# Attention and a feed-forward layer on eight cores: weight loads moved to ScalarE's queue, projections one head further ahead, first steps of x and the values reordered

## The chip, the cores and the metric

One Trainium2 chip, all 8 of its cores, one program started once. Two cores work on one of four sequences. The metric is the device time of the slowest core in microseconds (us); lower is better. Engines are called as in the profile: PE is TensorE (PEld its weight loads), ACT ScalarE, DVE VectorE, POOL GpSimd, SP SyncE.

## The reference

x has the shape (4, 512, 1024), in float32:

```python
x = x + layernorm(attention(layernorm(x)))       # 32 heads of 32, causal, ALiBi bias, biases b_qkv and b_out
x = x + layernorm(ffn(layernorm(x)))             # ffn: (silu(x @ w_gate.T * s_gate) * (x @ w_up.T * s_up)) @ w_down.T * s_down
```

with w_qkv of 3072 x 1024, w_out of 1024 x 1024, and integer weights w_gate, w_up (2752 x 1024) and w_down (1024 x 2752). Keys and values are needed for all 512 tokens of a sequence, queries for a core's own tokens only.

## The kernel before

**Work of a core.** Tokens are held in four tiles of 128 (TT), in an order in which tiles 0 and 3 are the core's own (OWN), so that each core has two query tiles, 256 tokens, with 256 and 512 keys (WIDTH). All matmuls run on values rounded to fp32r. A float32 operand is split into a high and a low part, `hi` and `lo` = value - hi, and a product takes three passes: hi*hi, lo*hi, hi*lo (PASSES). In short: one float32 weight tile is loaded as `raw`, and its high part goes to another buffer, while the low part is written over the raw one.

**Engines.** The five engines run programs of their own, in the order written in `build`, and meet only at semaphores. Every transfer is issued by SyncE (`sp`), one after the other: a wait in that program holds back everything behind it.

**Start, lines 239 to 309 (SyncE), 442 to 462 (TensorE), 881 to 910 (VectorE).** Tile by tile, VectorE computes mean and variance (`statistics`), GpSimd the inverse root (`inverse_roots`), VectorE normalizes (`normalize`, L855), TensorE transposes (`transpose_x`, L442), ScalarE copies the high part (`x_high`, L664) and VectorE makes the low part (`low_rows`, L868). `values(half, t, ...)` (L409) projects token tile t to the values of 16 heads (a half, 512 columns) in 24 matmuls; half 0 is done ahead of the first head, half 1 is spread over heads 4 to 15. The banks of half 0's values are copied to `v_st` by ScalarE (`values_high`, L669) and VectorE (`values_low`, L882). The order of TensorE before head 0 is: transposes of tile t+1 in the middle of tile t's values for t = 0 to 2, queries and keys of group 0, values of tile 3, first three quarters of group 1's queries and keys.

**Queries and keys.** Heads are in 8 groups of four. A group g has two items, 2g (queries) and 2g+1 (keys), each 128 rows of w_qkv. An item's way is: SyncE loads 512 KB into `w_raw`, a ring of three (`load_wqk`, L258); GpSimd splits the weights (`split_wqk`, L1128 and L1130); TensorE runs 24 matmuls (`queries_keys`, L433); ScalarE copies the bank with bias to `qk_f` (`queries_keys_out`, L678); GpSimd splits that (`split_qk`, L1139 and L1141) ; SyncE writes both parts to DRAM (the spill, L274 and L276) and reads them back in three pieces as a stack of 96 partitions (the gather, L286), in which hi, hi and lo of the keys face hi, lo and hi of the queries, with two more rows for the bias. `stack(item)` holds these waits and transfers of SyncE.

**The loop of heads.** For m = 0 to 34, TensorE does: scores of head m (L526, one matmul per own tile, into `s_bank`), half of the fill, transposes of the probabilities of head m-1 (L534), the other half of the fill, and the products with the values of head m-2 (L555). VectorE adds the mask and takes the maximum (`biased`, L955), ScalarE takes the exponential (L715), then copies the transposed high part (L722), VectorE makes the low part (L977); of head m-3, ScalarE copies sums (L703, L707) and VectorE adds (L970). The fill of step m is 12 matmuls of queries and keys, QK_LEAD = 7 heads ahead, in m = 4 to 15 also 8 matmuls of the second half's values, and from head 25 on part of the projection with w_out (L471, L479, `ahead`).

The other engines follow these leads. The copy of an item stands at m where `(m + QK_LEAD) // ITEM_STEPS - 1 == item` and m is odd. In SyncE's program each such step is `stack(item)`, then the load of item + 3; then come, in heads 16 to 23, one load of w_out each (L329, 512 KB), which must wait for the last of the values. The value weights of the second half (`load_wv(1, ...)`) go out in two pairs: one ahead of item 2's stack, one behind item 3's. They overwrite those of the first half, so that they wait for `v_done`. GpSimd makes their high part in heads 0 and 2 (L1164), ahead of `split_qk` of that step, and VectorE the low part in heads 2 to 5 (L877).

**Behind the heads.** The rest of the projection, 28 matmuls that keep the array in use, two layer norms, and 22 tiles of the feed-forward layer (L608, L630), whose weights SyncE loads.

## Time and profile before

| | |
|---|---|
| three runs, us | 395.59 (median), 391.99, 397.83 |
| profiled execution, its span on the slowest core, us | 395.5 |
| span of the fastest core (core 3), us | 383.9 |
| TensorE busy on the slowest core | 351.5 us, 89% |
| VectorE, ScalarE, GpSimd busy | 65%, 53%, 32% |

The profile is of one execution and shows core 6, the slowest, unless another is named. A line of a timeline merges equal instructions (x8) and gives their first start and their length together; the brackets hold the idle time of the engine before them and what ended it ("issue" is nothing that the profile shows, "<-DMA ..." a transfer). Names with q (SPq) are the part of an engine that issues transfers. Matmuls overlap by their latency, so their rate is read from one start to the next. The granted clock is given as a share of 2.4 GHz.

### The profile page before, as it was taken

Reading aid. Unit: us, or ns where it says so; the run is one execution under the profiler, and the core shown is the slowest. Engines: PE = TensorE matmul, PEld = TensorE weight load, DVE = VectorE, ACT = ScalarE, POOL = GpSimd, SP = SyncE. Lnnn points to the kernel's source line nnn. Section 1 sums busy time; section 2 is a strip of 40 time slices with the busy share of each in tenths; the row PEclk is TensorE's granted clock in tenths of the full one; section 3 lists DMA queues with packets and bytes.
Section 4 is the critical chain, followed back from the end, with each engine's and each line's share of the span. In section 5 each row is a group of like instructions: output and inputs, shape, how many; then the busy total and the mean of one; then the engine's idle time right before and its main releaser. Section 6 shows DMA issues by size and latency. Waiting matters only on the chain.

```text
span 395.5 us, 6128 instructions; the slowest of 8 cores (383.9 to 395.5 us)
## 1 busy us (share of the span) xinstructions
PE 351.5 (89%) x2148; PEld 307.3 (78%) x2148; DVE 257.7 (65%) x473; ACT 208.0 (53%) x359; POOL 128.0 (32%) x111
## 2 busy tenths in 40 slices
PE   1699979499999999897699979799999999999980
PEld 1488869388898889786577858599999999999950
DVE  4694026448557567868368767999977777777353
ACT  1532025436464566666377846468676567654311
POOL 0738647165455353558274700400000000000002
PEclk9999999889999999999699999989999999999995
DMA  6930775846426364776759050999999788610003
GB/s 171 353 121 2 191 190 206 228 133 186 123 63 193 102 165 147 204 206 194 240 158 304 29 161 0 283 319 338 342 340 348 287 302 291 232 32 2 1 0 110
DMA packets 27131, 72.15 MB, mean 182 GB/s; under 512 B 5477, under 2 KB 10741, under 8 KB 24406
## 3 DMA queue, kind: packets, MB, share of 16 engines
q1 hardware_dynamic: 27098, 71.73, 58.3%
q8 instruction: 18, 0.29, 0.3%
q14 instruction: 15, 0.12, 0.1%
HBM read 64.38 MB, written 7.42 MB: 182 GB/s over the span
## 4 chain that ended last, share of the span: by engine, by line
PE 64%; DVE 10%; DMA 8%; issue 8%; ACT 4%; POOL 3%; SPq 1%; DVEq 0%; ACTq 0%; POOLq 0%
PE bank L608 22%; PE bank L630 10%; PE bank L433 10%; PE bank L409 9%; PE bank L555 5%; DMA w_raw<-in_w_qk 3%; PE bank L534 3%; DVE probs L955 3%; PE bank L479 2%; DMA wv_raw<-in_w_v 2%; ACT pt_hi L722 2%; PE bank L526 2%; DVE bn L840 2%; DMA qk_dram<-qk_parts 1%; DMA k_stack<-qk_dram 1%
## 5 line engine op out<-in xcount | busy, mean ns | idle before, releaser
L977 DVE TENSOR_TENSOR pt_lo<-bank,pt_hi 128x256 fp32r<-128x256 f32 x64 | 35.6, 558 | 39.5 <-ACT pt_hi L722 38.3
L1101 POOL TENSOR_TENSOR rstd<-var_eps,neg_half 128x1 f32<-128x1 f32 x10 | 5.5, 549 | 158.5 <-DVE var_eps L843 158.5
L715 ACT ACTIVATE probs<-probs,neg_max 128x256 f32<-128x256 f32 x64 | 38.1, 613 | 28.3 <-DVE neg_max L955 26.4
L921 DVE TENSOR_REDUCE w_max<-gu_raw 128x1 f32<-128x1024 int32 (+1 forms) x44 | 51.9, 1184 | 0.0
L608 PE MATMUL bank<-yt_hi,gu_hi 128*128 128x256 f32 (+1 forms) x352 | 50.1, 286 | 0.7 <-ACT yt_hi L751 0.7
L608 PE MATMUL bank<-yt_lo,gu_hi 128*128 128x256 f32 (+1 forms) x352 | 50.1, 286 | 0.0
L608 PEld LDWEIGHTS bank<-yt_hi,gu_hi 128*128 128x128 f32 (+1 forms) x352 | 47.1, 192 | 2.5 <-ACT yt_hi L751 0.9
L955 DVE CUSTOM_DVE_ANT_0 probs<-bank,mask 128x256 f32<-128x256 f32 x64 | 33.1, 551 | 23.3 <-PE bank L526 22.1
L608 PEld LDWEIGHTS bank<-yt_lo,gu_hi 128*128 128x128 f32 (+1 forms) x352 | 46.0, 193 | 0.0
L739 ACT ACTIVATE gu_hi<-gu_raw 128x1024 fp32r<-128x1024 int32 (+1 forms) x44 | 44.9, 1029 | 0.0
L1130 POOL TENSOR_TENSOR w_lo<-w_raw,w_hi 128x1024 fp32r<-128x1024 f32 x16 | 39.3, 2457 | 1.3
L555 PE MATMUL bank<-pt_hi,v_st 128*96 128x256 f32 x128 | 32.0, 283 | 4.5 <-DVE o_t L970 4.4
L630 PE MATMUL bank<-wd_hi,h_hi 128*128 128x512 f32 x88 | 35.2, 400 | 0.0
L630 PE MATMUL bank<-wd_hi,h_lo 128*128 128x512 f32 x88 | 34.6, 393 | 0.0
L722 ACT ACTIVATE pt_hi<-bank 128x256 fp32r<-128x256 f32 x64 | 29.0, 484 | 10.1 <-PE bank L534 9.2
L555 PE MATMUL bank<-pt_lo,v_st 128*96 128x256 f32 x128 | 31.5, 280 | 0.0
L763 ACT ACTIVATE silu_g<-bank,scale_gu 128x256 f32<-128x256 f32 (+1 forms) x22 | 10.4, 473 | 39.3 <-PE bank L608 39.3
L1031 DVE SCALAR_TENSOR_TENSOR h_f<-bank,scale_gu,silu_g 128x256 f32<-128x256 f32 (+1 forms) x22 | 10.6, 481 | 29.8 <-ACT silu_g L763 29.8
L526 PE MATMUL bank<-k_stack,q_stack 98*128 98x256 f32 x64 | 17.6, 357 | 13.5 <-issue 11.5
L703 ACT ACTIVATE av_lo<-bank 32x256 f32<-32x256 f32 x32 | 12.0, 376 | 32.9 <-PE bank L555 32.5
L433 PE MATMUL bank<-xt_lo,w_hi 128*128 128x512 f32 (+1 forms) x128 | 28.8, 352 | 0.0
L433 PE MATMUL bank<-xt_hi,w_lo 128*128 128x512 f32 (+1 forms) x128 | 28.7, 352 | 0.0
(96 smaller groups left out, 720.7 us busy)
## 6 DMA issues: line engine op xcount, KB each, us to landing
gu_raw<-in_w_gu SPq DMA_DIRECT2D x21, 1024.0 KB, 9.9
wd_raw<-in_w_down SPq DMA_DIRECT2D x21, 512.0 KB, 11.0
w_raw<-in_w_qk SPq DMA_DIRECT2D x16, 512.0 KB, 6.5
k_stack<-qk_dram SPq DMA_DIRECT2D x24, 256.0 KB, 5.6
wv_raw<-in_w_v SPq DMA_DIRECT2D x8, 512.0 KB, 8.7
qk_dram<-qk_parts SPq DMA_DIRECT2D x16, 256.0 KB, 2.6
wo_raw<-in_w_out SPq DMA_DIRECT2D x8, 512.0 KB, 7.7
q_stack<-qk_dram SPq DMA_DIRECT2D x24, 128.0 KB
```

Of the source, the lines that this page charges most:

```text
L409: mm = nc.tensor.matmul(dst[:], xs[:, c, t * P:(t + 1) * P], ws[:, c, :], start=(r == 0), stop=(r == VP - 1))
L433: mm = nc.tensor.matmul(dst, ws[:, c, :], src, start=(r == 0), stop=(r == PASSES * KC - 1))
L555: mm = nc.tensor.matmul(av_bank[0:3 * HD, 0:QW].rearrange("p (t q) -> p t q", q=P), v_st[half][:, kb, hv // 2, parts, :].rearrange("p a d ...
L608: mm = nc.tensor.matmul(dst, ws[:, w, c, 0:rows], ys[:, c, :], start=(k == 0 and c == 0), stop=(k == len(passes) - 1 and c == KC - 1))
L630: mm = nc.tensor.matmul(o_bank[t][n][:], hs[0:count, t * P:(t + 1) * P], ws[0:count, n * N:(n + 1) * N], start=(j == 0 and k == 0), stop=( ...
L715: nc.scalar.activation(pr, pr, ACT.Exp, bias=neg_max[:, m % 2, i:i + 1], scale=-1.0).then_inc(exp_done, 1)
L722: nc.scalar.activation(pt_hi[n % 2][:, PT_START[i]:PT_START[i] + WIDTH[i] // P, :], tr_bank[i][:, 0:WIDTH[i]].rearrange("p (j q) -> p j q" ...
L739: nc.scalar.activation(gu_hi[j % GU_RING][:, w, :, 0:rows], gu_raw[n][:, w, :, 0:rows], ACT.Copy).then_inc(gu_hi_ready, 1)
L921: nc.vector.tensor_reduce(top, src, AX.XY if w < 2 else AX.X, ALU.max, apply_absolute_value=True).then_inc(seen, 1)
L955: nc.vector.tensor_tensor_reduce(out=probs[m % 2][:, at], in0=s_bank[i][:, 0:WIDTH[i]], in1=mask[:, at], scale=1.0, scalar=3e38, op0=ALU.a ...
L977: nc.vector.tensor_tensor(pt_lo[n % 2][at], tr_bank[i][:, 0:WIDTH[i]].rearrange("p (j q) -> p j q", q=P), pt_hi[n % 2][at].bitcast(F32), A ...
L1130: nc.gpsimd.tensor_tensor(w_lo[n][:], w_raw[n][:], w_hi[n][:].bitcast(F32), ALU.subtract).then_inc(w_lo_ready[n], 1)
```

## The change

- SyncE's program keeps all loads up to `bias_qk` and the constants, then only `stack(item)` for the 16 items in order, and the small load of the bias row behind item 11.
- ScalarE's program issues the other loads of w_raw (13, each behind its copy of an item, or behind the exponentials and copies of the head), the second half's value weights (two loads behind the copy of tile 3's values, two in head 0), and the eight of w_out (heads 16 to 23).
- QK_LEAD is 8. Copies and splits of an item now stand at even m, four heads ahead of the group's first head. Group 1's queries and keys are projected whole before head 0.
- TensorE's order before head 0: transposes 0; values 0 first half; transposes 1; values 0 second half; values 1 first half; transposes 2; values 1 second half; transposes 3; queries and keys 0; values 2; queries and keys 1; values 3. VectorE's low part of tile 2's values moves behind the loop.
- ScalarE copies x's tile 0 behind the first weight split and no longer behind the second.
- VectorE fills a tile of zeros (`blank`), on which TensorE runs 12 matmuls first. The fills of ones in `v_st` move from VectorE to GpSimd.
- w_v is laid out so that each load of 512 KB is one block of DRAM.

```diff
 ITEM_STEPS = HPG // 2
-QK_LEAD = 7
+QK_LEAD = 8
 QK_DONE = HEADS - QK_LEAD
...
 KEEP_WARM = 28
+WARM_UP = 12
 EPS = 1e-5
...
         o_sum = [sb(f"o_sum{n}", [P, QW], F32) for n in range(2)]
+        blank = sb("blank", [P, N], F32R, at=cursor[0])
         o_hi = sb("o_hi", [P, KC, QW], F32R)
...
         zeros_ready = sem("zeros_ready")
+        blank_ready, ones_set = sem("blank_ready"), sem("ones_set")
         const_ready, ones_ready, chain = sem("const_ready"), sem("ones_ready"), sem("chain")
...
-                wait(sp, qk_done, n - RING + 1)
-                sp.dma_start(w_raw[n % RING][:], w_qk[n // 2, n % 2]).then_inc(w_loaded[n % RING], 16)
-            def load_wv(half, first, last):
-                wait(sp, v_done, half * TT)
+                sp.dma_start(w_raw[n][:], w_qk[n // 2, n % 2]).then_inc(w_loaded[n], 16)
+            def load_wv(first, last):
                 for k in range(first, last):
-                    sp.dma_start(wv_raw[:, 2 * k:2 * k + 2, :], w_v[half, :, 2 * k:2 * k + 2, :]).then_inc(wv_loaded[k], 16)
+                    sp.dma_start(wv_raw[:, 2 * k:2 * k + 2, :], w_v[0, k]).then_inc(wv_loaded[k], 16)
...
             sp.dma_start(ident[:], ident_in).then_inc(ident_loaded, 16)
-            load_wv(0, 0, KC // 4)
+            load_wv(0, KC // 4)
             for t in range(1, TT):
...
                 if t == 1:
-                    load_wv(0, KC // 4, KC // 2)
+                    load_wv(KC // 4, KC // 2)
             for n in range(RING):
...
                              k_rows_dram).then_inc(rows_k, 16)
-            for item in range(RING):
-                if item == RING - 1:
-                    load_wv(1, 0, KC // 4)
-                load_wqk(item + RING)
+            for item in range(2 * GROUPS):
                 stack(item)
-            for m in range(HEADS):
-                item = (m + QK_LEAD) // ITEM_STEPS - 1
-                if m % ITEM_STEPS == 1 and item < 2 * GROUPS:
-                    stack(item)
-                    if m == 1:
-                        load_wv(1, KC // 4, KC // 2)
-                    if item + RING < 2 * GROUPS:
-                        load_wqk(item + RING)
-                c = m - (V2_FIRST + TT * VP // V2_STEP)
-                if 0 <= c < KC:
-                    sp.wait_ge(v_done, 2 * TT)
-                    sp.dma_start(wo_raw[:, c, :], w_out[:, c, :]).then_inc(wo_loaded[c], 16)
-                if m == VHEADS + 2:
+                if item == GROUPS + RING:
...
         def _(pe):
+            pe.wait_ge(blank_ready, 1)
+            for _ in range(WARM_UP):
+                nc.tensor.matmul(proj_bank[0][:], blank[:, 0:P], blank[:], start=True, stop=True)
             pe.wait_ge(ident_loaded, 16)
...
+            cut = VP // 2
             transpose_x(0)
-            for t in range(TT - 1):
-                wait(pe, v_lo_ready, t - 1)
-                cut = VP // 2
-                values(0, t, 0, cut, v1_banks[t % 2])
-                transpose_x(t + 1)
-                values(0, t, cut, VP, v1_banks[t % 2])
+            values(0, 0, 0, cut, v1_banks[0])
+            transpose_x(1)
+            values(0, 0, cut, VP, v1_banks[0])
+            values(0, 1, 0, cut, v1_banks[1])
+            transpose_x(2)
+            values(0, 1, cut, VP, v1_banks[1])
+            transpose_x(3)
             pe.wait_ge(xt_hi_ready, 2 * TT)
...
             queries_keys(0, 0, QK)
-            wait(pe, v_lo_ready, TT - 2)
-            values(0, TT - 1, 0, VP, v1_banks[(TT - 1) % 2])
-            queries_keys(1, 0, QK_LEAD * QK_STEP - QK)
+            pe.wait_ge(v_lo_ready, 1)
+            values(0, 2, 0, VP, v1_banks[0])
+            queries_keys(1, 0, QK)
+            pe.wait_ge(v_lo_ready, 2)
+            values(0, 3, 0, VP, v1_banks[1])
             pe.wait_ge(rows_k, 32)
...
                         pe.wait_ge(zeros_ready, 4)
+                        pe.wait_ge(ones_set, 2)
...
-            for k in range(KC // 2):
+            def load_wqk(n):
+                if n < 2 * GROUPS:
+                    act.wait_ge(qk_done, n - RING + 1)
+                    act.dma_start(w_raw[n % RING][:], w_qk[n // 2, n % 2]).then_inc(w_loaded[n % RING], 16)
+            def load_wv(first, last):
+                act.wait_ge(v_done, TT)
+                for k in range(first, last):
+                    act.dma_start(wv_raw[:, 2 * k:2 * k + 2, :], w_v[1, k]).then_inc(wv_loaded[k], 16)
+            split_wv(0)
+            x_high(0)
+            for k in range(1, KC // 2):
                 split_wv(k)
-                if k == 1:
-                    x_high(0)
-            for t in range(TT):
-                if t >= 1:
-                    x_high(t)
-                    values_high(0, t - 1)
+            x_high(1)
+            values_high(0, 0)
+            x_high(2)
+            values_high(0, 1)
+            x_high(3)
             act.wait_ge(const_ready, 2)
...
                 queries_keys_out(item)
-            values_high(0, TT - 1)
-            queries_keys_out(2)
+                load_wqk(item + RING)
+            values_high(0, 2)
+            for item in range(2, 4):
+                queries_keys_out(item)
+                load_wqk(item + RING)
+            values_high(0, 3)
+            load_wv(0, KC // 4)
...
                 item = (m + QK_LEAD) // ITEM_STEPS - 1
-                if m % ITEM_STEPS == 1 and item < 2 * GROUPS:
+                if m % ITEM_STEPS == 0 and QK_LEAD // ITEM_STEPS <= item < 2 * GROUPS:
                     queries_keys_out(item)
...
                                              ACT.Copy).then_inc(pt_hi_ready, 1)
+                if m == 0:
+                    load_wv(KC // 4, KC // 2)
+                if m % ITEM_STEPS == 0 and QK_LEAD // ITEM_STEPS <= item < 2 * GROUPS:
+                    load_wqk(item + RING)
                 v = (m - V2_FIRST) * V2_STEP
...
                     values_high(1, v // VP)
+                c = m - (V2_FIRST + TT * VP // V2_STEP)
+                if 0 <= c < KC:
+                    act.wait_ge(v_done, 2 * TT)
+                    act.dma_start(wo_raw[:, c, :], w_out[:, c, :]).then_inc(wo_loaded[c], 16)
                 c = m - QK_DONE + WO_EARLY
...
+            nc.vector.memset(blank[:].bitcast(F32), 0.0).then_inc(blank_ready, 1)
             nc.vector.memset(neg_half[:], -0.5).then_inc(const_ready, 1)
...
             normalize(x_in[0], x_in[0], norm, xn_ready)
-            for half in range(2):
-                nc.vector.memset(v_st[half][:, :, :, 2, :].bitcast(F32), 1.0).then_inc(ones_ready, 1)
             for t in range(TT):
...
                     low_wv(KC // 2 - 1)
-                if t >= 1:
+                if 1 <= t < TT - 1:
                     values_low(0, t - 1)
...
             nc.vector.tensor_scalar(bias_qk[:, 0:GROUPS], bias_qk[:, 0:GROUPS], -SCALE, None, ALU.mult).then_inc(const_ready, 1)
-            values_low(0, TT - 1)
-            dve.wait_ge(ones_ready, 2)
+            for t in range(2, TT):
+                values_low(0, t)
...
                     nc.vector.memset(w_max[:], 0.0).then_inc(ones_ready, 1)
-                    dve.wait_ge(ones_ready, 3)
+                    dve.wait_ge(ones_ready, 1)
             low_outputs(GROUPS - 1, slice(0, P), 0)
...
+            for half in range(2):
+                nc.gpsimd.memset(v_st[half][:, :, :, 2, :].bitcast(F32), 1.0).then_inc(ones_set, 1)
             pool.wait_ge(const_ready, 1)
...
                 split_wqk(item)
-            for item in range(RING):
+            for item in range(RING + 1):
                 split_qk(item)
-                if item < RING - 1:
-                    split_wqk(RING + item)
+                if item >= 1:
+                    split_wqk(item - 1 + RING)
...
                 item = (m + QK_LEAD) // ITEM_STEPS - 1
-                if m % ITEM_STEPS == 1:
+                if m % ITEM_STEPS == 0 and item >= QK_LEAD // ITEM_STEPS:
                     if item < 2 * GROUPS:
...
         "w_qk": lay(w_qkv[:2 * DIM].reshape(2, GROUPS, P, KC, P).transpose(1, 0, 4, 3, 2)),
-        "w_v": lay(w_qkv[2 * DIM:].reshape(2, N, KC, P).transpose(0, 3, 2, 1)),
+        "w_v": lay(w_qkv[2 * DIM:].reshape(2, N, KC // 2, 2, P).transpose(0, 2, 4, 3, 1)),
         "b_qk": lay(b_qkv[:2 * DIM].reshape(2 * GROUPS, P).T),
...
```

## Rows read from the trace of the kernel before

**Rows 1.** The page's first line: span, instructions, spread over the cores.

```profile
span 395.5 us, 6128 instructions; the slowest of 8 cores (383.9 to 395.5 us)
```

**Rows 2.** Timeline of TensorE, core 6, scores: start us, us, what [idle before <-releaser].

```profile
56.98 0.59 PE L526 MATMUL bank<-k_stack,q_stack 98*128 98x256 f32 x2 [2.01 <-DMA k_stack<-qk_dram]
...
76.55 0.98 PE L526 MATMUL bank<-k_stack,q_stack 98*128 98x256 f32 x2 [5.05 <-issue]
...
150.21 0.51 PE L526 MATMUL bank<-k_stack,q_stack 98*128 98x256 f32 x2
...
167.81 0.59 PE L526 MATMUL bank<-k_stack,q_stack 98*128 98x256 f32 x2 [1.19 <-issue]
...
191.22 0.98 PE L526 MATMUL bank<-k_stack,q_stack 98*128 98x256 f32 x2 [5.25 <-issue]
...
224.67 0.51 PE L526 MATMUL bank<-k_stack,q_stack 98*128 98x256 f32 x2
```

**Rows 3.** Timeline of TensorE, core 3, scores of heads 4 and 16.

```profile
72.78 0.58 PE L526 MATMUL bank<-k_stack,q_stack 98*128 98x256 f32 x2 [2.65 <-issue]
...
143.53 0.51 PE L526 MATMUL bank<-k_stack,q_stack 98*128 98x256 f32 x2
```

**Rows 4.** Busy time by stretch: us, engines' busy us (count), then granted clock, DMA share, GB/s.

```profile
76.50:78.00 1.50, 1.45 (x4) 1.29 (x5) 0.86 (x3) 0.39 (x1) 0.18 (x1) 0.50 1.03 412
...
191.20:193.00 1.80, 1.78 (x5) 1.51 (x6) 1.16 (x5) 0.54 (x2) 0.00 (x0) 0.50 1.00 389
```

**Rows 5.** Waits of SyncE's queue: us in total, times, longest us.

```profile
SPq L273 <- POOL qk_parts L1139: 58.6, 10, 8.9
```

**Rows 6.** Timeline of SyncE's queue, spill and gather of group 6's keys.

```profile
174.23 0.92 SPq L329 DMA_DIRECT2D wo_raw<-in_w_out  x2
...
176.39 0.39 SPq L276 DMA_DIRECT2D qk_dram<-qk_parts  x1
183.76 1.27 SPq L286 DMA_DIRECT2D k_stack<-qk_dram  x3
```

**Rows 7.** Timelines of GpSimd and VectorE before head 0.

```profile
15.77 0.55 POOL L1101 TENSOR_TENSOR rstd<-var_eps,neg_half 128x1 f32<-128x1 f32 x1
...
27.90 3.08 DVE L855 TENSOR_SCALAR x_in<-x_in,mean_var,rstd 128x512 f32<-128x512 f32 x2
...
33.03 1.29 DVE L868 TENSOR_TENSOR xt_lo<-bank,xt_hi 128x512 fp32r<-128x512 f32 x2 [1.45 <-ACT xt_hi L664]
```

**Rows 8.** Timeline of TensorE before head 0.

```profile
29.04 1.98 PE L409 MATMUL bank<-wv_hi,xt_hi 128*128 128x512 f32 x8
...
35.41 1.11 PE L433 MATMUL bank<-xt_hi,w_hi 128*128 128x256 f32 x8
...
43.75 1.98 PE L409 MATMUL bank<-wv_hi,xt_hi 128*128 128x512 f32 x8
...
53.90 1.07 PE L433 MATMUL bank<-xt_lo,w_hi 128*128 128x512 f32 x4
```

**Rows 9.** Tile of the value weights: issues (ns min/median/max) and landing.

```profile
L264 SPq DMA_DIRECT2D wv_raw<-in_w_v x8: 430/432/1542, 2.1 to 70.2; - x8
...
DMA to landing us min/median/max: 7.8/8.7/11.3
```

**Rows 10.** Timeline of GpSimd, during head 4: split of queries, then w_hi.

```profile
80.10 0.40 POOL L1139 TENSOR_SCALAR qk_parts<-qk_f 128x256 fp32r<-128x256 f32 x1
...
81.28 1.04 POOL L1128 TENSOR_SCALAR w_hi<-w_raw 128x1024 fp32r<-128x1024 f32 x1
```

**Rows 11.** Timeline of ScalarE, copy of group 6's keys.

```profile
173.62 0.69 ACT L678 ACTIVATE qk_f<-bank,bias_qk 128x512 f32<-128x512 f32 x1
```

**Rows 12.** Page, DMA issues: count, KB each, us from issue to landing.

```profile
qk_dram<-qk_parts SPq DMA_DIRECT2D x16, 256.0 KB, 2.6
```

**Rows 13.** Busy time by stretch, two heads with queries, and heads 26 to 30.

```profile
154.94:161.75 6.81, 6.81 (x58) 6.72 (x57) 4.51 (x14) 5.95 (x13) 4.88 (x4) 1.00 0.21 79
203.02:224.67 21.65, 20.55 (x124) 16.64 (x122) 16.75 (x41) 18.18 (x35) 13.47 (x7) 1.00 0.64 187
```


## The prediction

> **What bounds the kernel now.** I read the page's first line, then the waits of TensorE, then its timeline. The cores' spans go from 383.9 to 395.5 us [rows 1]: a wide spread for cores that execute the same instructions, so something irregular costs up to 11.6 us. The timeline shows where. The reader is to see one pair of score matmuls (L526) for each head, with the idle time before it in brackets [rows 2]. Call T(m) the start of head m's scores. On core 6, the slowest, T(0)=56.98 after 2.01 us of idle time, T(4)=76.55 after 5.05, T(20)=167.81 after 1.19, T(24)=191.22 after 5.25, T(31)=224.67. Heads 0, 4, 20 and 24 are the first of their groups of four: the scores wait there for the stacked queries and keys. On core 3, whose span is the 383.9, T(4) is 72.78 [rows 3]. Behind head 31 there are 395.5-224.67=170.8 us.
>
> The two long waits also cost what follows them: the granted clock was 0.50 there, 1.2 GHz [rows 4]. Why the stacks are late is seen in SyncE's queue. It waited 58.6 us for GpSimd's split of queries and keys [rows 5], and the weight loads stand in the same queue: at 174.23 two loads of w_out go out, the second spill of a group's keys right behind them at 176.39, and the gather of that spill can be issued only at 183.76, 7.4 us later [rows 6].
>
> The sum goes by the profiled execution: its span is 395.5 us and the middle run is 395.59, so I count nothing around the span.
>
> **Step 1, the start.** VectorE's two fills of ones move to GpSimd, which has nothing else then; VectorE gets one fill of 128x512. Twelve matmuls on zeros run before the identity's transposes, while TensorE would be idle; at half the pace of step 2's 0.232 us they take 5.6 us. ScalarE copies x's first tile one weight split earlier, which helps VectorE by that split, 1.1 us. But the inverse root for x's second tile stands in GpSimd's queue behind two low weight parts, and it begins at 15.77 [rows 7] because these end then, not because of VectorE. They begin as before. So I count the whole step as 0, between -1.1 and +1.1 (the latter if the warm-up matmuls hold up the first transpose). The other layout of w_v moves the same 512 KB per load: 0.
>
> **Step 2, the projections before head 0.** Now the queries begin at 35.41, behind tile 2's values, whose second half covers the copies of x's tile 3. After the change tile 3 is transposed right behind tile 1's values, which end at 29.04, where tile 2's next part begins now, and the queries stand directly behind these transposes [rows 8]. Tile 3 is normalized only at 27.90+3.08=30.98 [rows 7]. Then VectorE has the low parts of tile 1's values and of x's tile 3 to make; the latter take 1.29 us for two of 512 columns, so the former, one of 512, takes 0.65, and the queries wait for the last of them: 32.9. (The transposes and ScalarE's copy run beside the first.) TensorE has 0.9 us of work from 29.04 to 32.9, so 3.0 us are new idle time. All else only changes places. Queries and keys of a group took 43.75-35.41=8.34 us for 24 matmuls of 256 columns and 24 of 512, worth 36 of 512: 0.232 each. The lead of 8 puts 12 more key matmuls here, 2.8 us. TensorE's end of this part, now 54.97, becomes 54.97+2.8+3.0=60.8. Idle time in pieces may halve the clock (0 to 2 us); it didn't after the 2.01 us before head 0, so I take 0.4, the lower part: 61.2. The first stack is there by then, for its keys are complete 8.3 us behind 32.9, at 41.2, and the longest chain I know (step 5) takes 17.6. So T(0)=61.2 against 56.98: **+4.2**.
>
> **Step 3, heads 0 to 3.** The fill has the same matmuls (12 on keys of group 1 become 12 of group 2), so 71.50-56.98=14.5 us, T(4)=75.7 if nothing waits. Group 1's stack has 19 us from its keys' copy, and the wait of 5.05 goes. What is late next: the values of tile 3 now come last, so the value weights of the second half can be loaded only from about 61.8. ScalarE issues two of them there and two at about 64.5. A load took 7.8/8.7/11.3 us (least, median, most) [rows 9]; with 9 the second pair is there at 73.5. GpSimd takes them in order: the last copy ends by 74.6, the split of queries takes 1.2, the copy w_hi for group 3's queries 1.04 [rows 10]: 76.8. TensorE wants it at 76.05, a head earlier than with a lead of 7. **A wait of 1.0** (0 to 4), T(4)=76.7. Now it is 76.55: up to here nothing is gained but that the long idle time is gone.
>
> **Step 4, heads 4 to 15.** With the half clock core 6 took 150.21-76.55=73.7 us; core 3, which had waited 2.65 only, took 143.53-72.78=70.75 [rows 3]. TensorE is dense here, so one issue of 0.43 us on ScalarE every second head (what SyncE's issues took at the least and in the median, [rows 9]) is covered by it. T(16)=76.7+70.75=147.5.
>
> **Step 5, heads 16 to 23.** 191.22-150.21=41.0; without 1.19 and 5.25 it is 34.6. The chain from ScalarE's copy of group 6's keys (173.62, [rows 11]) to the scores (191.22) took 17.6 us, of which 7.4 are the spill behind two w_out loads; a spill takes 2.6 in the median [rows 12], and with that the chain is 13. The time for it grows from three heads to four, two of 3.4 us and two of 5.2, less 0.9 to the copy: 16.3. So the waits go. The Trainium skill (DMA: Bandwidth & Descriptors, Queues, rings and completion order) says that each DMA engine takes turns between the queues it has work for, by which a spill in SyncE's queue doesn't stand behind ScalarE's weights; before has a single queue, so no run here shows it yet. ScalarE gets 8 issues for w_out and 2 for w_raw. In two heads with queries to project it was busy 5.95 of 6.81 us [rows 13]: 0.43 free per head for an issue of 0.43. I take 0.2 for each of the four such heads, 0.8 in all (0 to 7: ten issues of the 1.54 us of the longest, less what is free). T(24)=147.5+34.6+0.8=182.9.
>
> **Step 6, heads 24 to 31.** These took 224.67-191.22=33.5 us, with 2.8 us of key matmuls that now stand in step 2: 30.7. The five heads from 203.02 took 4.33 each, with VectorE busy 16.75 and ScalarE 18.18 of 21.65 [rows 13]; seven of these are 30.3. I take 30.5, T(31)=213.4. The 170.8 us behind it have the same instructions: **384.2 us**, 11.3 less than 395.5.
>
> **Rivals.** *The value weights are late* (step 3). For it: landings go up to 11.3, and GpSimd's queue is in order. Then 64.5+11.3=75.8, with two copies 77.9, split and w_hi 80.1: a wait of 4 us, and the half clock again (73.7-70.75=2.9): 384.2-1+4+2.9=**390.1**. Against it: SyncE's queue no longer adds loads of its own there.
>
> *The DMA engines are shared, and landings stay long.* The Trainium skill (DMA: Bandwidth & Descriptors, Issuing engines are not separate DMA queues) says that issuing from several engines saves only the time of issuing. As a mechanism of this kernel: the chain stays at 17.6 us, against 16.3 for groups 5 and 6 and four heads of 4.33 less 0.9, 16.4, for group 7: 1.3+1.3+1.2=3.8, so 388.0, and with the half clock after one of them **391**. For it: landings of 11.3 us for 512 KB show a crowd that no order of issue removes. Against: loads now go out one per head.
>
> *ScalarE becomes the bound.* It issues 21 loads in and next to the loop of heads, and each holds back an exponential or a copy that TensorE or VectorE waits for. From (395.5-383.4)/21=0.58 us per issue on the path on, the kernel is slower than before; at 0.8 it is 383.4+16.8=**400**. For it: the 1.54 us. Against: in heads 4 to 15 TensorE has far more to do than ScalarE.
>
> *It doesn't do what it says*: the stacks are late because of GpSimd's splits and not of the order in SyncE's queue, and both waits stay: about **395**. Against: the 7.4 us from spill to gather.
>
> **How the numbers follow.** Forecast 0.58, late value weights 0.17, shared engines 0.17, ScalarE 0.05, no effect 0.03. Predicted: 384.2. The range is 379 (nothing waits, nothing on ScalarE, no half clock: 384.2-0.4-1-0.8=382, and 3 for runs that differ) to 393 (either middle rival, and 2 more). 2% is about what a measurement can tell from no change; it lies at 387.7. Faster by over 2%: the forecast and a part of the rivals with short waits, 0.62. Within 2%: 0.34. Slower by over 2%, above 403.5: 0.04.
>
> **What would show it.** Right: T(0) near 61, no idle time over 2 us before heads 4, 20 and 24, no clock of 0.50 behind head 0, T(16)-T(4) near 70.8, the cores within 6 us, gathers issued within 4 us of their spill. Wrong: idle time before head 4's first query matmul that GpSimd's w_hi ends (first rival), ScalarE busy throughout heads 16 to 23 (third), T(31) above 218, or other than 170.8 us behind it.

## The result, and the profile after

The changed kernel took 399.03 us (median of 4 runs) against 396.13 for the kernel before: ratio 1.0129 [1.0073 to 1.0186], 1.3% slower. The chip has a slower state that some executions fall into, so every ratio and interval here compares fast executions alone, while the medians are of all (the traces of `queue_wv`, `queue_w_raw`, `lead_and_order_before`, `v3_first_synce` and `v3_first_w_out_synce` are of slow ones). The prediction of 384.2 us and its range of 379 to 393 were wrong. The page of the changed kernel begins with (before: [rows 1])

```profile
span 398.8 us, 6153 instructions; the slowest of 8 cores (383.5 to 398.8 us)
```

The cores lie 15.3 us apart, where the forecast wanted 6. Core 6 is the slowest again. Its score matmuls on the timeline of TensorE (now L514; before: [rows 2]) are, for heads 0, 4, 5, 16, 20, 24 and 31:

```profile
64.18 0.59 PE L514 MATMUL bank<-k_stack,q_stack 98*128 98x256 f32 x2 [1.46 <-issue]
...
78.70 0.58 PE L514 MATMUL bank<-k_stack,q_stack 98*128 98x256 f32 x2 [0.65 <-issue]
...
89.63 0.52 PE L514 MATMUL bank<-k_stack,q_stack 98*128 98x256 f32 x2
...
155.04 0.51 PE L514 MATMUL bank<-k_stack,q_stack 98*128 98x256 f32 x2
...
178.14 0.98 PE L514 MATMUL bank<-k_stack,q_stack 98*128 98x256 f32 x2 [5.82 <-issue]
...
196.64 0.51 PE L514 MATMUL bank<-k_stack,q_stack 98*128 98x256 f32 x2
...
228.29 0.51 PE L514 MATMUL bank<-k_stack,q_stack 98*128 98x256 f32 x2
```

The waits of 5 us before heads 4 and 24 are gone, and two others came: head 0 starts 7.2 us later than before, and head 20 waits 5.82 (before 1.19). Head 4 takes 10.9 us. This is how the other cores read as well: head 0 at 61.6 to 67.2 (before 55.2 to 58.2) with a wait of 1.46 on all eight; head 4 takes 10 us or more on seven (before 6.6 to 9.5); head 20 waits 3.0, 6.6 and 5.8 on cores 1, 2 and 6. Against the forecast, core 6 lost 3.0 us up to head 0, 0 in heads 0 to 3, 4.6 in heads 4 to 15, 6.2 in heads 16 to 23, 1.1 behind them, and won 0.3 in the rest: 384.2+3.0+4.6+6.2+1.1-0.3=398.8. The time is that of the slowest core; in the mean over the cores the span of the profiled execution is 392.0 us (before 391.2).

**Head 20.** The timeline of SyncE's queue at the spill and gather of group 5's keys (before, for group 6: [rows 6]), and the two loads of ScalarE's queue just ahead of it:

```profile
156.97 0.34 ACTq L674 DMA_DIRECT2D w_raw<-in_w_qk  x1
157.34 0.45 ACTq L743 DMA_DIRECT2D wo_raw<-in_w_out  x1
...
157.50 0.34 SPq L273 DMA_DIRECT2D qk_dram<-qk_parts  x1
158.83 0.34 SPq L275 DMA_DIRECT2D qk_dram<-qk_parts  x1
165.37 1.37 SPq L285 DMA_DIRECT2D k_stack<-qk_dram  x3
```

In the kernel before, the same spill and gather, with the last weight load issued 9 us earlier, read:

```profile
158.72 0.33 SPq L276 DMA_DIRECT2D qk_dram<-qk_parts  x1
160.05 1.68 SPq L286 DMA_DIRECT2D k_stack<-qk_dram  x3
```

After the change no weight load stands in SyncE's queue, and yet the gather goes out 6.5 us behind the second spill (before 1.3); the forecast wanted 4 at most. Two loads of 512 KB were issued 0.5 and 0.2 us ahead of the first spill. More follow at 161.26, 165.34 and 165.75, the last two beside the gather. The tile of the stacked keys, from 160 to 180 us, says how long its three transfers took:

```profile
DMA to landing us min/median/max: 6.3/9.9/11.6
```

and the queues between 156 and 178 us (packets, MB, share of the 16 DMA engines' time; q1 is SyncE's queue, q10 ScalarE's):

```profile
q10 hardware_dynamic: 829, 3.04, 47.9%
q1 hardware_dynamic: 956, 1.53, 31.8%
```

The weights have more of the DMA engines' time than the transfers that TensorE waits for. The gather took 5.4/6.1/6.3 us before. The other cores say which loads matter: all eight issue two loads just ahead of the spill, and it lands in 4.9 to 7.9 us (before 2.0 to 2.8). But on cores 0, 3, 5 and 7 the whole gather is issued 1.1 to 1.3 us ahead of the next load and lands in 3.4 to 7.2 us, without a wait; on cores 2 and 6 the next load is issued with its first piece, and its pieces take 6.3 to 12.4 us; on cores 1 and 4 only the third piece meets it, and takes 9.9 and 8.1.

**Head 4.** GpSimd's timeline around the start of head 4 (before: [rows 10]):

```profile
68.36 1.06 POOL L1181 TENSOR_SCALAR wv_hi<-wv_raw 128x1024 fp32r<-128x1024 f32 x1 [4.81 <-DMA wv_raw<-in_w_v]
70.39 1.05 POOL L1181 TENSOR_SCALAR wv_hi<-wv_raw 128x1024 fp32r<-128x1024 f32 x1 [0.97 <-DMA wv_raw<-in_w_v]
76.95 1.05 POOL L1181 TENSOR_SCALAR wv_hi<-wv_raw 128x1024 fp32r<-128x1024 f32 x1 [5.51 <-DMA wv_raw<-in_w_v]
78.90 1.07 POOL L1181 TENSOR_SCALAR wv_hi<-wv_raw 128x1024 fp32r<-128x1024 f32 x1 [0.90 <-DMA wv_raw<-in_w_v]
79.94 0.41 POOL L1154 TENSOR_SCALAR qk_parts<-qk_f 128x256 fp32r<-128x256 f32 x1
...
81.12 1.05 POOL L1143 TENSOR_SCALAR w_hi<-w_raw 128x1024 fp32r<-128x1024 f32 x1
```

The four value-weight loads took 5.5/9.2/12.8 us to land (least, median, most; before, for all eight, 7.8/8.7/11.3 [rows 9]). TensorE's first query matmul of head 4 waits for that w_hi, and its clock falls to the lower level (busy PE, granted clock, DMA share, GB/s; before: [rows 4]):

```profile
82.31 1.62 PE L417 MATMUL bank<-xt_hi,w_hi 128*128 128x256 f32 x6 [3.02 <-POOL w_hi L1143]
```

```profile
80.00:82.00 2.00, 0.00 (x0) 0.65 0.19 66
82.00:84.00 2.00, 1.69 (x7) 0.50 0.56 162
```

**Head 0.** The first difference stands in TensorE's timeline at tile 1's transposes and first values:

```profile
18.31 1.97 PE L426 MATMUL bank<-ident,x_in 128*128 128x128 f32 x8 [1.23 <-DVE x_in L871]
...
24.00 1.98 PE L393 MATMUL bank<-wv_hi,xt_hi 128*128 128x512 f32 x8
```

and before:

```profile
19.00 1.11 PE L442 MATMUL bank<-ident,x_in 128*128 128x128 f32 x8 [0.83 <-DVE x_in L855]
...
22.71 1.98 PE L409 MATMUL bank<-wv_hi,xt_hi 128*128 128x512 f32 x8
```

The transposes start earlier, but the stretch takes 5.7 us instead of 3.7, and tile 1's values are 1.3 us late. Around tile 3's transposes (before: [rows 8]):

```profile
28.53 1.97 PE L393 MATMUL bank<-wv_lo,xt_hi 128*128 128x512 f32 x8
31.72 0.63 PE L426 MATMUL bank<-ident,x_in 128*128 128x128 f32 x4 [1.22 <-DVE x_in L871]
32.81 0.65 PE L426 MATMUL bank<-ident,x_in 128*128 128x128 f32 x4 [0.46 <-DVE x_in L871]
34.92 0.83 PE L417 MATMUL bank<-xt_hi,w_hi 128*128 128x256 f32 x5 [1.46 <-ACT xt_hi L653]
```

The queries start at 34.92 (forecast 32.9), because VectorE normalizes tile 3 later than before [rows 7]:

```profile
29.20 3.55 DVE L871 TENSOR_SCALAR x_in<-x_in,mean_var,rstd 128x512 f32<-128x512 f32 x2
```

At the other end, tile 3's values are the last thing in front of the scores, and the scores wait for their copies, ScalarE's and behind it VectorE's low part: ScalarE's starts at 62.76, when the last matmul of the values ends.

```profile
62.76 0.60 ACT L658 ACTIVATE v_st<-bank 128x512 fp32r<-128x512 f32 x1 [4.75 <-PE bank L393]
62.76 0.87 ACTq L680 DMA_DIRECT2D wv_raw<-in_w_v  x2
```

The second line shows one thing more: ScalarE's queue issues two loads in 0.87 us while ScalarE itself copies. In the whole execution ScalarE was busy 208.4 us, before 208.0.

### The profile page after: what moved, and what is told of

Its sections match the earlier page's. It is cut to its first block, busy times and chain, and to the rows that moved or that the text cites. A ratio compares the mean times of both kernels' runs of the same rounds, so it can differ in the third digit from the quotient of the medians.

```text
span 398.8 us, 6153 instructions; the slowest of 8 cores (383.5 to 398.8 us)
## 1 busy us (share of the span) xinstructions
PE 359.4 (90%) x2160; PEld 312.3 (78%) x2160; DVE 258.7 (65%) x472; ACT 208.4 (52%) x359; POOL 129.1 (32%) x113
## 4 chain that ended last, share of the span: by engine, by line
PE 67%; DVE 10%; issue 9%; POOL 5%; ACT 4%; DMA 2%; SPq 0%; ACTq 0%; DVEq 0%; POOLq 0%
PE bank L597 22%; PE bank L417 13%; PE bank L619 10%; PE bank L393 9%; PE bank L544 5%; PE bank L522 3%; PE bank L467 2%; DVE probs L970 2%; ACT pt_hi L729 2%; DMA wv_raw<-in_w_v 2%; DVE x_in L871 2%; PE bank L514 2%; DVE bn L856 1%; POOL wv_lo L1138 1%; POOL wv_hi L1181 1%
## 5 line engine op out<-in xcount | busy, mean ns | idle before, releaser
L597 PE MATMUL bank<-yt_hi,gu_hi 128*128 128x256 f32 (+1 forms) x352 | 50.9, 289 | 0.7 <-ACT yt_hi L767 0.7
L970 DVE CUSTOM_DVE_ANT_0 probs<-bank,mask 128x256 f32<-128x256 f32 x64 | 33.0, 552 | 10.8 <-PE bank L514 10.7
L1145 POOL TENSOR_TENSOR w_lo<-w_raw,w_hi 128x1024 fp32r<-128x1024 f32 x16 | 38.4, 2401 | 1.3
L729 ACT ACTIVATE pt_hi<-bank 128x256 fp32r<-128x256 f32 x64 | 29.0, 486 | 12.1 <-PE bank L522 11.3
L417 PE MATMUL bank<-xt_hi,w_hi 128*128 128x512 f32 (+1 forms) x128 | 29.7, 363 | 4.5 <-POOL w_hi L1143 3.0
L779 ACT ACTIVATE silu_g<-bank,scale_gu 128x256 f32<-128x256 f32 (+1 forms) x22 | 10.5, 476 | 41.8 <-PE bank L597 41.8
L522 PE MATMUL bank<-ident,probs 128*128 128x128 f32 x192 | 29.0, 283 | 1.3 <-DVE pt_lo L992 0.9
L522 PEld LDWEIGHTS bank<-ident,probs 128*128 128x128 f32 x192 | 23.7, 145 | 6.2 <-issue 3.3
```

The lines of the kernel that those rows point to most:

```text
L417: mm = nc.tensor.matmul(dst, ws[:, c, :], src, start=(r == 0), stop=(r == PASSES * KC - 1))
L522: tr = nc.tensor.transpose(tr_bank[i][:, j * P:(j + 1) * P], probs[(m - 1) % 2][:, START[i] + j * P:START[i] + (j + 1) * P], ident[:])
L597: mm = nc.tensor.matmul(dst, ws[:, w, c, 0:rows], ys[:, c, :], start=(k == 0 and c == 0), stop=(k == len(passes) - 1 and c == KC - 1))
L729: nc.scalar.activation(pt_hi[n % 2][:, PT_START[i]:PT_START[i] + WIDTH[i] // P, :], tr_bank[i][:, 0:WIDTH[i]].rearrange("p (j q) -> p j q" ...
L970: nc.vector.tensor_tensor_reduce(out=probs[m % 2][:, at], in0=s_bank[i][:, 0:WIDTH[i]], in1=mask[:, at], scale=1.0, scalar=3e38, op0=ALU.a ...
L1145: nc.gpsimd.tensor_tensor(w_lo[n][:], w_raw[n][:], w_hi[n][:].bitcast(F32), ALU.subtract).then_inc(w_lo_ready[n], 1)
```

## The experiments

Each kernel was timed against the kernel before on the same chip; chips differ from group to group, so experiments are compared by their ratios. "Waits" are the idle times in front of a group's first scores, on the cores of the profiled execution.

### The first steps: values of tile 3 first, no warm-up, the order of before

`v3_first` (ScalarE's copies and value-weight loads move alike):

```diff
             values(0, 2, 0, VP, v1_banks[0])
-            queries_keys(1, 0, QK)
             pe.wait_ge(v_lo_ready, 2)
             values(0, 3, 0, VP, v1_banks[1])
+            queries_keys(1, 0, QK)
```

> Theory 1: the loss before head 8 comes from tile 3's values standing last ahead of head 0: their copy costs 1.46 us before head 0, and the value weights of the second half are late, so that GpSimd's w_hi stalls head 4 (3.0 us, and 2.7 at half clock). With these values ahead of group 1's queries and keys I expect no wait before head 0 (T(0) 1.3 us earlier in relation to the other terms), T(5)-T(4) at 5.3 to 7 us on nearly all cores instead of 10 to 12, and the run 4 to 7 us below the changed kernel. Rival, the start alone matters (half clock after the warm-up, tile 3 transposed without cover): then T(5)-T(4) stays above 9 and the run gains under 2 us.

398.5 us, 1.0108 [1.0073, 1.0143], not the 4 to 7 us of gain expected. The wait at head 0 went on all cores (head 0 at 59.6 to 63.2), and head 4 took 5.3 to 8.0 us, since the value weights go out and land earlier (on core 6 the first pair at 54.91 instead of 62.76). But head 4 then waited 2.8 to 5.4 us and head 20 5.2 to 6.0 on three cores. What the two places gained went into the new wait in front of head 4: head 5 starts at 87.6 us in the mean over the cores, in the changed kernel at 88.5.

`no_warm_up` (`WARM_UP = 0`):

> Theory 2: the twelve matmuls on zeros raise the clock early and it falls again in the idle time before 12 us, so that the values of tile 0 and the transposes of tile 1 run at half clock up to 22 us. Without them I expect tile 1's values (first matmul) to begin near 22.7 us instead of 24.0, T(0) 1 to 2 us earlier and the run 1 to 1.5 us below the changed kernel. Rival, the 1.2 us are due to other things (the later copy of x, the landing of the weights): no difference beyond 0.3 us.

400.48 us, 1.0135 [1.0094, 1.0176]: nothing gained, as the rival had it. Tile 1's values start at 23.96 on core 6, with the warm-up at 24.00.

`old_order` (TensorE, ScalarE and VectorE take the first steps in the order of before; loads and lead as changed):

> The first steps of TensorE, ScalarE and VectorE in the order of the kernel before (tile 3 transposed inside tile 2's values, tile 3's values ahead of group 1), with the lead of 8 and the loads in ScalarE's queue. Theory 1 in full: T(0) near 59 to 60 (12 key matmuls more than before, 2.8 us), no wait at head 4, and 6 to 9 us below the changed kernel, so about 1% faster than the kernel before. If the order costs nothing and only the queues do, it stays within 2 us of the changed kernel.

396.73 us, 1.0025 [0.9993, 1.0057]: the order of the first steps costs about 1.0% of the time, most of the loss of 1.3%. The forecast of this run, 6 to 9 us below the changed kernel and 1% faster than the kernel before, was still too high. Head 0 at 58.5 to 64.0, with a wait of 1.4 to 5.8 for its stack, head 4 took 5.3 us on six cores; head 20 still waited 4.3 to 6.5 on three.

### Which loads, and where

`loads_in_synce` (the loads before head 1 stay with ScalarE):

```diff
                     stack(item)
...
+                        sp.wait_ge(qk_done, item + 1)
+                        sp.dma_start(w_raw[item % RING][:], w_qk[(item + RING) // 2, (item + RING) % 2]).then_inc(w_loaded[item % RING], 16)
...
+                    sp.wait_ge(v_done, 2 * TT)
+                    sp.dma_start(wo_raw[:, c, :], w_out[:, c, :]).then_inc(wo_loaded[c], 16)
```

> The loop's loads of w_raw and w_out go out from SyncE again, each behind its step's stack; the loads before head 1 stay with ScalarE. Theory 3: the waits before head 20 (3.0 to 6.6 us on three cores) come from ScalarE's loads being served beside the spills and gathers of groups 4 to 6, which before were ahead of the loads in one queue: with the loads behind them I expect no wait over 1.5 us before head 20 and T(24)-T(16) near 35 on all cores, 2 to 4 us below the changed kernel. Rival, the queue of SyncE was what made the stacks late and the DMA engines are full either way: waits before heads 20 and 24 as large or larger (2 to 5 us each), and the run the same or slower.

397.93 us, 1.0061 [1.003, 1.0092]. No wait at head 20 on any core, 1.8 at most at head 24, but one of 0.4 to 2.8 at head 28 on seven cores, where the changed kernel has none. Head 4 still took 9 to 10.8 us on seven cores.

`w_out_in_synce` (only w_out's loads, behind the stacks):

> The changed kernel with the w_out loads alone back in SyncE's queue behind the stacks; w_raw's loads stay in ScalarE's. If the bytes of w_out beside w_raw are what crowds the gather of head 20's stack: no wait over 1.5 us before head 20 on any core, as with both moved back, and 397.5 to 398.5 us. If the w_raw loads alone do it (each is issued by ScalarE just as the spill's own item is done): waits of 4 us or more before head 20 on two or more cores stay, 398 to 399.5 us.

No wait at head 20 on any core, so in the changed kernel it was w_out's loads that made it. On core 6 its gather goes out at 164.17 and the w_out loads right behind it at 165.48, and the stacked keys' transfers land in

```profile
DMA to landing us min/median/max: 4.9/5.8/6.4
```

against 6.3/9.9/11.6. The time was a miss all the same: 401.78 us, 1.0185 [1.0124, 1.0246]. Head 24 waited 3.6 and 2.7 us on two cores; why the time came out above the expected 397.5 to 398.5 stays open.

Then the same question from the other side: the kernel before, lead 7 and first steps untouched, with nothing but the queue of the loads changed, and with the queue the moment at which each goes out. `queue_only` moves all three groups of loads, `queue_w_raw`, `queue_wv` and `queue_w_out` the one that they name. In ScalarE's program:

```diff
                 queries_keys_out(item)
+                load_wqk(item + RING)
             values_high(0, TT - 1)
+            load_wv(0, KC // 4)
             queries_keys_out(2)
...
+                if m == 1:
+                    load_wv(KC // 4, KC // 2)
+                if m % ITEM_STEPS == 1 and item < 2 * GROUPS:
+                    load_wqk(item + RING)
...
+                    act.wait_ge(v_done, 2 * TT)
+                    act.dma_start(wo_raw[:, c, :], w_out[:, c, :]).then_inc(wo_loaded[c], 16)
```

> The kernel before (lead of 7 heads, its own first steps, its own layout) with nothing but the loads moved to ScalarE's queue: w_raw from the fourth item, the second half of the value weights, w_out. Theory A (loads in their own queue lengthen spills and gathers): waits of 4 to 8 us before head 20 on three or more cores and before head 24, since the lead of 7 heads leaves 2.8 us less room; 397 to 402 us, ratio 1.005 to 1.015. Rival (as forecast: without loads ahead of it a spill goes out at once and the stacks come earlier): no wait over 2 us before heads 20 and 24, 391 to 394 us.

> The kernel before with nothing but w_raw's loads (from the fourth item) moved to ScalarE's queue. queue_only lost 20 us; this asks for w_raw's part of it. If SyncE's queue had held these loads back behind the gathers: waits before heads 0 and 4 grow by 1 to 3 us each, none over 3 us before head 20, 397 to 400 us. If w_raw's loads are harmless in their own queue: 394 to 396 us, waits as before.

> The kernel before with nothing but the value weights' second half moved to ScalarE's queue. Theory: its first half, 1 MB issued as tile 3's values end, runs beside the spill and gather of head 0's stack, which nothing hides with a lead of 7 heads: a wait of 4 to 8 us before head 0 on six or more cores, about as long before head 4, none over 3 us before head 20, 400 to 404 us. Rival: the step of head 4 gets 3 us shorter since the value weights come earlier, and pays for it: 394 to 397 us.

> The kernel before with nothing but w_out's loads moved to ScalarE's queue. Theory: they run beside the spill and gather of heads 20 and 24: waits of 4 to 8 us before head 20 (0 to 2.6 before), nothing changes before head 17, 399 to 402 us. Rival (w_raw's loads in the same queue were needed to crowd the gather, since SyncE holds those back here): waits before heads 20 and 24 within 1.5 us of before's, 394 to 396.5 us.

| kernel | us | ratio | waits at head 0 | head 4 | head 20 |
|---|---|---|---|---|---|
| before (profile) | 395.5 | 1 | 0.3 to 2.7 | 2.5 to 5.9 | 0 to 2.6 |
| queue_w_raw | 397.75 | 1.0051 [1.0017, 1.0086] | 0.8 to 3.2 | 2.6 to 7.5 | 1.7 to 4.5 |
| queue_wv | 403.89 | 1.0203 [1.0155, 1.025] | 3.3 to 8.7 | 1.9 to 7.6 | 0 to 2.4 |
| queue_w_out | 399.91 | 1.0147 [1.0092, 1.0203] | 0 to 2.6 | 1.2 to 4.8 | 2.3 to 8.5 |
| queue_only | 415.16 | 1.055 [1.0486, 1.0614] | 4.0 to 9.3 | 6.2 to 8.7 | 4.0 to 9.9 |

The queue alone costs 5.5%, four times the whole change, and each group costs in its own place: the value weights at head 0, w_out at head 20, w_raw a little of both (1.7 to 4.5 us at head 20, where the expectation for it allowed 3). The parts add up to 4.0%; together they are worse. `queue_only` was expected at 1.005 to 1.015.

### Ahead of the gather, or beside it?

`queue_wv_later` is `queue_wv` with one line moved:

```diff
-            load_wv(0, KC // 4)
             queries_keys_out(2)
+            load_wv(0, KC // 4)
```

> As queue_wv, but ScalarE issues the first half of the value weights' second half behind the copy of the next item's queries instead of ahead of it, at about 52.5 us instead of 49.6, so behind the issue of head 0's gather (50.2 to 51.5) and even 1 us later than SyncE issued it in the kernel before (51.5). Theory (loads in a queue of their own run beside a gather, at its cost): head 0 still waits 4 to 8 us on most cores and k_stack's first three transfers land in 7 us or more; 399 to 404 us. Rival (it was that they came ahead of the gather, and took their turn before it): the wait at head 0 falls to before's 0.3 to 2.7 us, 394 to 396.5 us.

399.96 us, 1.0134 [1.0048, 1.0221]. Here my theory fell, and the rival held for head 0, though not for the time (394 to 396.5): the wait at head 0 was 0 to 2.0 us on seven cores. Core 2 shows it best. In `queue_wv` the two loads are 1 us ahead of the gather of head 0's keys (timeline, and behind it the landing of the gather's three transfers):

```profile
49.71 0.94 ACTq L681 DMA_DIRECT2D wv_raw<-in_w_v  x2
50.74 2.85 SPq L286 DMA_DIRECT2D k_stack<-qk_dram  x3
...
63.39 0.98 PE L522 MATMUL bank<-k_stack,q_stack 98*128 98x256 f32 x2 [8.10 <-DMA k_stack<-qk_dram]
```

```profile
DMA to landing us min/median/max: 8.5/9.8/10.5
```

and in `queue_wv_later` 3 us behind it:

```profile
51.17 1.27 SPq L286 DMA_DIRECT2D k_stack<-qk_dram  x3
...
54.20 0.87 ACTq L681 DMA_DIRECT2D wv_raw<-in_w_v  x2
...
57.17 0.59 PE L522 MATMUL bank<-k_stack,q_stack 98*128 98x256 f32 x2 [0.26 <-DMA k_stack<-qk_dram]
```

```profile
DMA to landing us min/median/max: 3.5/4.5/5.0
```

In the kernel before, SyncE issued them 1.3 us behind the start of that gather, which landed in 4.1/5.1/6.2. The cores that seem not to fit show it piece by piece. In `queue_wv` the wait was shortest (3.3 us) on core 5, where the loads went out between the gather's pieces:

```profile
48.83 1.29 SPq L286 DMA_DIRECT2D k_stack<-qk_dram  x3
49.54 0.87 ACTq L681 DMA_DIRECT2D wv_raw<-in_w_v  x2
```

```profile
DMA to landing us min/median/max: 3.0/4.6/8.5
```

The two pieces issued ahead of the loads (48.83, 49.19) landed in 3.0 and 4.6 us, the one behind them (49.81) in 8.5. In `queue_wv_later` the eighth core, core 4, waited 6.5 us: its gather went out late, at 51.82, the loads came at 52.69 beside its third piece (52.66), and that piece took 9.1 us, the two ahead 3.5 and 4.0. So 1 MB issued 1 us ahead of a gather, though in another queue, adds 4.7 us to its landing (9.8-5.1); the same 1 MB issued behind it adds none. At the 215 to 252 GB/s that core 0's DMA engines moved from 56 to 62 us in `queue_wv`, 1 MB is 4.2 to 4.9 us. The total stayed slow, it seems, because the same thing now happened one step on (read from the trace, not tested by an edit): the second pair of loads went out at 61.42 on core 5, ahead of the spill at 64.69, and the gather followed at 72.03, 6.0 us behind that spill's second part (2.2 us in the kernel before), and head 4 waited 8.9 us there, 2.0 to 7.7 on the others.

### The lead, and versions that put the parts together

`lead_and_order_before`: lead 8, order of before, the smaller edits, and all loads in SyncE's queue. `order_before_synce`: the same, but the value weights and the w_raw loads of the four items ahead of head 0 stay with ScalarE.

> The changed kernel with the first steps in the order of before and with every weight load in SyncE's queue again (each pair of w_raw loads and the value weights' second half ahead of a stack, as before, w_out behind the stacks' spills); the lead of 8 heads, the warm-up matmuls and the value weights' layout stay. Theory A (in a queue of their own the loads run beside spills and gathers and lengthen them; lead 8 by itself is good): no wait over 1.5 us before head 0 or head 20 on any core, head 0 begins at 57.5 to 61 (some 3 us behind before, for 12 key matmuls more), 393 to 395.5 us, ratio 0.994 to 1.000. Theory B (the lead of 8 is what costs, since it delays head 0 and what hangs on it): 397 or more, head 0 at 60 or later and not made good by head 20.

> As lead_and_order_before (first steps in the order of before, w_raw and w_out loaded by SyncE behind the stacks, lead of 8 heads), but the value weights' second half stays in ScalarE's queue. If the late value weights were that run's loss: the step of head 4 falls from 12 to 13 us to 5.3 to 7, TensorE's clock is not at 0.50 behind head 4, no wait before head 20, and it is as fast as v3_first_synce, 391 to 394 us, unless their bytes beside head 0's stack make head 0 wait (2 to 5 us, as in old_order): then 394 to 396. If the lead itself costs: 397 to 398.5, with head 4's step unchanged.

397.89 us, 1.0074 [1.0039, 1.0108], against 393.97 us, 0.9975 [0.9942, 1.0009]. With SyncE the value weights' second pair goes out at 71.01 on core 6, behind the gather of group 1's keys, w_hi is late by 4.9 us and head 4 takes 12.0 to 13.2 us on all cores. With ScalarE it takes 5.2 to 5.3 on seven, though head 0 waits 1.4 to 6.5. So for the value weights the other queue seems to pay, once the lead is 8: there SyncE's order held back what was urgent. They weren't moved alone, so part of the gain may be w_raw's.

`v3_first_synce` (`v3_first` and `loads_in_synce` together), `v3_first_w_out_synce` (only w_out's loads back), and `v3_first_synce_cold` (no warm-up matmuls):

> The changed kernel with tile 3's values ahead of group 1's queries and keys, and w_raw's and w_out's loads of the heads' stretch back in SyncE's queue behind the stacks. If the two losses add (each edit alone took 0.2 and 0.7 per cent off the loss of 1.3 per cent): no wait before heads 0 and 20, step of head 4 at 8 us or less, 396 to 397.5 us, ratio 1.000 to 1.005. If the time saved before head 5 is only handed on to a later wait: as the changed kernel with the loads in SyncE's queue, 397.5 to 398.5 us, with waits of 2 us or more before heads 24 or 28.

> The changed kernel with tile 3's values ahead of group 1's queries and keys and only the w_out loads back in SyncE's queue; w_raw's stay in ScalarE's. If w_raw's loads beside the spills do no harm by themselves: as v3_first_synce, 391 to 394 us, no wait before head 20. If they do: k_stack lands in 5.5 us or more in the median instead of 4.6, waits of 3 us or more before head 4 as in v3_first, 395 to 398 us.

> v3_first_synce without the twelve warm-up matmuls. If they buy nothing, as no_warm_up said: the same time within 0.3 per cent and head 0 at the same time within 0.5 us in the mean over the cores. If the clock at 0.50 between 12 and 22 us is theirs: 1 to 2 us less.

394.09 us, 0.9914 [0.9865, 0.9963]; 398.72 us, 1.0019 [0.9972, 1.0066]; 390.94 us, 0.9889 [0.9844, 0.9934]. In the first, head 4 takes 5.3 to 7.7 us, head 20 waits nowhere, and k_stack lands in 4.6 us in the median (6.1 in the changed kernel). With w_raw's loads at ScalarE head 4 waits 2.5 to 5.9 us (0.5 to 3.8). The first reading did not hold when the same kernel was timed again (`v3_first_synce_again`: 1.0015 [0.9986, 1.0044], where 0.998 to 1.003 was expected if the first was luck; head 4 waits 0.6 to 4.8, k_stack lands in 5.3), so no cost of w_raw's loads is clear of the noise here. The version without warm-up and its twin with it were then timed beside one another:

> The kernel of v3_first_synce_cold (changed kernel, tile 3's values first, w_raw and w_out loaded by SyncE behind the stacks, no warm-up matmuls) beside its twin with them, on one chip. If the warm-up costs: ratio 0.985 to 0.994 here and 0.996 to 1.003 for the twin. If it is nothing: both ratios within 0.004 of each other, between 0.990 and 1.000.

> The twin with the twelve warm-up matmuls (the kernel of v3_first_synce). If they cost: 0.996 to 1.003. If they are nothing: within 0.004 of cold_pair.

394.28 us, 0.9964 [0.9929, 0.9999], and 395.45 us, 1.0014 [0.9981, 1.0047]. The version without warm-up beats the kernel before in both its readings, by 0.4% (barely clear of noise) and 1.1%, and with that the changed kernel; it is the best found. That it beats its twin isn't shown: the two intervals just overlap, the ratios differ by 0.005, which neither expectation covers, and `no_warm_up` gained nothing. Head 0 starts at 62.6 us in the mean over the cores without and at 63.2 with the warm-up.

## Why the prediction was wrong

**Step 1 (start, 0)** was short by 1.3 us on core 6, outside its 1.1 either way (0.5 in the mean over the cores). The warm-up doesn't hold up the transposes, and the first value matmuls come 1.9 us earlier than before. Then the granted clock falls to 0.50, from about 12 to 22 us, and tile 1's values start at 24.00 (before 22.71). Without the warm-up they start there as well, so it isn't the cause; what in the new start is, stays open.

**Step 2 (T(0)=61.2)** was 3.0 us short. The queries start 2.0 us later than forecast (34.92, not 32.9): VectorE normalizes tile 3 at 29.20 instead of 27.90 [rows 7], which is step 1's 1.3 handed on, and in 3.55 us instead of 3.08. The second part was a term put at nothing without a reason: the scores wait 1.46 us for the copies of tile 3's values, which the new order puts last. The 0.4 for half clock was not used: 2.0+1.46-0.4=3.1.

**Step 3 (heads 0 to 3 14.5 us, wait 1.0)**: 78.70-64.18=14.5, exactly as worked out. The wait at head 4 had the right mechanism and was mis-sized, 3.02 instead of 1.0, and the half clock behind it, priced in the first rival at 2.9, came too: 76.34 us from head 4 to head 16 against 70.75+1.0, 4.6 more. Of the rival "the value weights are late" the place and the chain were right and the prices near: a wait of 4 (3.02), and 2.9 for the half clock (4.6-2.0=2.6). It should have had the larger chance, for with a load landing in 11.3 us [rows 9] there was no room.

**Step 5 (T(24)-T(16)=35.4) is the step whose mechanism failed.** Steps 1 to 4 lost more, 7.6 us of the 14.6, but by terms that were too small. Step 5 took the spill's 7.4 us behind two loads [rows 6] for a property of SyncE's queue, and took them off. They were the price of bytes issued ahead, and ScalarE's queue issues them earlier still: each load follows the copy of its item at once, ahead of the split, spill and gather of the same item. In SyncE's program most loads of the loop came behind an item's gather, so that its waits, which I had read as a fault, kept the weights out of the gather's way. Head 20 waited 5.82 us instead of 0, and what follows ran at half clock: 41.6 us, where core 0, which did not wait, took 189.63-154.94=34.7. The rival "the DMA engines are shared" named the mechanism; as it was priced (1.3 us a group) it was too small, since it kept the chain's 17.6 us and didn't let it grow (from the copy of group 5's keys at 156.03 to the scores at 178.14 it took 22.1). The Trainium skill (DMA: Bandwidth & Descriptors, Issuing engines are not separate DMA queues) says that issuing from another engine saves the issue time alone. The runs agree that nothing more is gained: the queue by itself took 415.16 us. The Trainium skill (DMA: Bandwidth & Descriptors, Queues, rings and completion order) says that each DMA engine takes turns between queues. From that I concluded that a small transfer keeps its pace beside a large one; the 9.8 us of `queue_wv`'s gather against 5.1 show that this one did not. How the engines took their turns, no run here shows.

**ScalarE as the bound**: no. Its queue issues beside its copies, heads 16 to 23 on core 0 took 34.7 us against 34.6 without any of the 0.8. **Step 6** took 31.65 us instead of 30.5, on core 0 31.7 as well: taking the 2.8 us of key matmuls out saved 1.8, and part of that is the half clock that followed the wait at head 24 before; where the rest went stays open. **The rest** took 170.5 us (170.8).

**The lead of 8** was taken to remove waits for 2.8 us. It does that (`queue_only` 1.055, with a lead of 8 in `old_order` 1.0025), but with all loads in SyncE's queue the kernel is slower for it (1.0074), since head 4 then wants its weights a head earlier; both readings contain the smaller edits too. With both faults mended (`v3_first_synce`, three readings from 0.991 to 1.0015) the kernel is about as fast as the one before and not 2.9% faster: head 4 still waits 0.5 to 4.8 us there, where the forecast had 1.0.

## What to carry to other kernels

Before a load is moved to another queue, write down what it stands behind now and what it will stand ahead of: in this kernel it was the order of issue across both queues that decided how long a gather took, not the queue it stood in. A large load goes out behind the small urgent transfer of the same step. A queue's blocking wait may be the only thing that keeps this order. When a change removes a wait at one place, price the same engine's next user, here GpSimd's copies behind the value weights, with the longest landing in the trace and not with the median.

## What the runs showed of the hardware

- A 256 KB gather piece pays for the 512 KB loads issued ahead of it in another queue, and not for those issued behind it: in `queue_wv` 8.5 to 10.5 us on core 2 with two loads ahead, in `queue_wv_later` 3.5 to 5.0 with the same two behind.
- ScalarE's DMA issues didn't hold up its activations: the profile shows both at 62.76 us, and its busy time is 208.4 us against 208.0 with 25 loads more in its queue.
- Twelve warm-up matmuls didn't bring tile 1's values forward (24.00 us, without them 23.96). On core 6 the first two pairs of value matmuls, 512 columns each, then start 0.73 us apart (10.87 and 11.60); without the warm-up 1.02 (10.58 and 11.60) and then 0.85 (12.46 and 13.31). 1024 columns in 0.85 us are the pace of the lower level, 1.2 GHz, in stretches whose granted clock reads 1.00. There the granted clock of a stretch doesn't tell the pace of its matmuls:

```profile
12.00:16.00 4.00, 3.34 (x8) 0.54 1.04 328
```

```profile
12.00:16.00 4.00, 3.10 (x8) 1.00 1.02 316
```

(windows of TensorE, core 6, of the changed kernel and of `no_warm_up`: busy us and count, granted clock, DMA share, GB/s; eight matmuls each).
